# A three-layer interaction network: the last fold of x2 on VectorE, the gathers behind the folds over 15 tiles, and a new cut of layer 0's loads

**Profiler page.** The page is one execution under the profiler, slowest core; times in us unless marked ns, Lnnn a source line. Parts: engine busy times, 40 slices in busy tenths (PEclk is TensorE's granted clock), DMA queues, the critical chain, the costliest instruction groups (busy, mean ns, idle before and its releaser), DMA issues.

```text
span 1345.5 us, 21705 instructions
## 1 busy us (share of the span) xinstructions
PE 1266.1 (94%) x5782; PEld 984.9 (73%) x5782; DVE 1027.9 (76%) x3308; ACT 761.2 (57%) x2607; POOL 1091.3 (81%) x1088
## 2 busy tenths in 40 slices
PE   2289899999999999999999999999999999999998
PEld 2257676787768877688767877688776887778787
DVE  4068698778977788777877879777887878977883
ACT  2146565546655566555655566555665556655673
POOL 7658888888888888888888888888888887765573
PEclk9699999999999999999999999999999999999999
DMA  9542231322313142222313223131231314121000
GB/s 268 95 134 57 36 107 41 87 60 32 112 30 84 51 87 72 52 71 36 100 49 87 55 32 109 27 94 52 54 105 23 93 34 99 57 84 57 1 1 1
DMA packets 127371, 91.77 MB, mean 68 GB/s; under 512 B 84120, under 2 KB 89760, under 8 KB 126992
## 3 DMA queue, kind: packets, MB, share of 16 engines
q1 hardware_dynamic: 117012, 87.46, 24.5%
q0 software_dynamic: 9984, 2.58, 2.7%
q10 hardware_dynamic: 252, 0.34, 0.1%
HBM read 86.53 MB, written 3.81 MB: 67 GB/s over the span
## 4 chain that ended last, share of the span: by engine, by line
PE 74%; POOL 14%; DVE 6%; issue 4%; DMA 1%; ACT 1%; SPq 0%; POOLq 0%; DVEq 0%; ACTq 0%
PE y L532 17%; PE y L534 17%; PE y L533 17%; PE l L504 10%; POOL e_land L413 7%; PE tl L557 5%; PE gr L543 4%; POOL psum L430 4%; DVE acc L928 3%; POOL psum L434 2%; POOL total L439 1%; PE tl L578 1%; DVE pairs L879 1%; PE gr L495 1%; DMA x0p<-x_scratch 1%
## 5 line engine op out<-in xcount | busy, mean ns | idle before, releaser
L748 ACT ACTIVATE prods<-y,e_sc 128x128 f32<-128x128 f32 x2048 | 585.6, 376 | 501.0 <-PE y L534 314.5
L928 DVE SCALAR_TENSOR_TENSOR acc<-y,e_sc,acc 128x128 f32<-128x128 f32 x2688 | 738.5, 342 | 163.6 <-PE y L534 161.4
L532 PE MATMUL y<-w1hi,x1hi 128*128 128x512 f32 (+1 forms) x1280 | 582.7, 455 | 18.1 <-DVE acc L928 13.9
L534 PE MATMUL y<-w1hi,x1lo 128*128 128x512 f32 (+1 forms) x1280 | 495.8, 387 | 0.0
L533 PE MATMUL y<-w1lo,x1hi 128*128 128x512 f32 (+1 forms) x1280 | 495.1, 387 | 0.0
L430 POOL TENSOR_TENSOR psum<-psum,prods 128x512 f32<-128x512 f32 x256 | 348.7, 1362 | 97.3 <-ACT prods L748 70.1
L413 POOL DMA_INDIRECT e_land<-in_tbl,ids_sb x312 | 308.2, 988 | 88.6 <-issue 63.5
L532 PEld LDWEIGHTS y<-w1hi,x1hi 128*128 128x128 f32 x1280 | 241.4, 189 | 103.7 <-issue 24.9
L533 PEld LDWEIGHTS y<-w1lo,x1hi 128*128 128x128 f32 x1280 | 241.5, 189 | 69.7 <-issue 28.5
L534 PEld LDWEIGHTS y<-w1hi,x1lo 128*128 128x128 f32 x1280 | 240.3, 188 | 49.4
L504 PE MATMUL l<-pairs,w0t 128*128 128x512 f32 x384 | 196.5, 595 | 0.0
(11 more groups left out here) (94 smaller groups left out, 593.0 us busy)
## 6 DMA issues: line engine op xcount, KB each, us to landing
x0s<-x_scratch SPq DMA_DIRECT2D x160, 256.0 KB, 3.3
x0r<-x_scratch SPq DMA_DIRECT2D x64, 252.0 KB
x0a<-x_scratch SPq DMA_DIRECT2D x32, 256.0 KB, 6.4
x0l<-x_scratch SPq DMA_DIRECT2D x180, 28.0 KB
e_land<-in_tbl,ids_sb POOLq DMA_INDIRECT x312
gram<-in_L_rec_W SPq DMA_DIRECT2D x2, 2496.0 KB, 12.7
x_scratch<-e_land SPq DMA_DIRECT2D x32, 104.0 KB
x0p<-x_scratch SPq DMA_DIRECT2D x32, 78.0 KB
```

Of the source, the lines that this page charges most:

```text
L532: pe.matmul(bank[:, 0:w], lhsT=hi, rhs=w1hi[:, cols], start=True, stop=False)
L534: pe.matmul(bank[:, 0:w], lhsT=lo, rhs=w1hi[:, cols], start=False, stop=True).then_inc(ready, 1)
L748: ins = act.activation(prods[:, e, j * H:(j + 1) * H], bank[:, j * H:(j + 1) * H], ACT.Copy, scale=e_sc[:, q % 2, d, k * JB + j:k * JB + j ...
L928: ins = dve.scalar_tensor_tensor(a, yj, x, a, ALU.mult, ALU.add)
```

**Starting point.**

| What | Number |
|---|---|
| Time, median of 3 runs (lowest to highest) | 1345.09 us (1344.73 to 1347.08) |
| Profiled execution: its own time, and its span | 1347.33 us, 1345.5 us |
| TensorE busy | 1266.1 us (94%) |
| GpSimd busy | 1091.3 us (81%) |
| VectorE busy | 1027.9 us (76%) |
| ScalarE busy | 761.2 us (57%) |
| One gather on GpSimd (line 413, 312 of them) | 988 ns |
| One add of prods into psum4 (line 430, 256 of them) | 1362 ns |
| Idle VectorE ahead of a tile's first multiply-add (line 923), waiting for GpSimd's total | 65.1 us |
| VectorE's sums of W0 in the setup (line 844): 48 of them, from 15.63 us on | 4.87 us |
| Last gather of the first batch starts | 50.49 us |

**Computes.**

```python
e = jnp.stack([tbl_f[ids[:, f]] for f in range(39)], axis=1)     # X0: (1024, 39, 16)
Xi, res = e, []
for W, b in ((W0, b0), (W1, b1), (W2, b2)):                       # 128 maps each
    Wr = W.reshape(128, 39, Xi.shape[1])
    Xi = jnp.einsum('hjk,bjd,bkd->bhd', Wr, e, Xi) + b[None, :, None]
    res.append(Xi.sum(axis=2))
h = jnp.concatenate([*res, dense_ctx], axis=1)                    # (1024, 400)
h = jnp.maximum(h @ W_top1 + b_top1, 0.0)
h = jnp.maximum(h @ W_top2 + b_top2, 0.0)
y = h @ W_top3
```

**Patch.** The last fold of tile n (x2t from total) moves from GpSimd to VectorE, at step 6 of tile n + 1, and GpSimd waits for it before it writes total again. A tile's gathers come after its folds, two or three in each of the tiles 9 to 15 (18 fields) and 0 to 7 (21 fields). In layer 0 the sixth full block now holds 6 fields with all 20 shifts, and the left-over pairs are the 20 of the last field, laid out in new rows of x0l. For the first chunk x0p is loaded first, and x0r goes by ScalarE's queue ahead of x0l.

```diff
--- before.py
+++ after.py
@@ -28,15 +28,19 @@
 
 
 J_WIDE, S_WIDE, T_WIDE = 32, 4, 5
-J_REST, S_REST = F - J_WIDE, 18
-S_LEFT = SHIFTS - S_REST
-N_LEFT = J_REST * S_LEFT
-LEFT_AT = (0, 32, 64)
+J_REST = F - 1 - J_WIDE
+N_LEFT = SHIFTS
 LEFT_CHUNKS = 2
+
+LEFT_UP, LEFT_LOW, LEFT_REM = (20, 104), (0, 40), (64, 84)
+
+LEFT_ROWS = (((0, 2), (64, 1)), ((40, 1), (84, 2)))
+LEFT_LOADS = 2 * sum(len(rows) for rows in LEFT_ROWS)
+
+LEFT_LOW_ROWS = (slice(0, 20), slice(32, 64))
 T_FULL = T_WIDE + 1
 T0 = T_FULL + 1
 W0_TILES = T_FULL + LEFT_CHUNKS
-LEFT_LOADS = 2 * LEFT_CHUNKS * len(LEFT_AT)
 FX = F + SHIFTS - 1
 WRAP = SHIFTS - 1
 ROW = B * D
@@ -60,7 +64,7 @@
 S_X1, S_XL = 32, 34
 S_ESC = 3
 
-S_GRAM = 6
+S_FOLD, S_GRAM = 6, 6
 DIAG_AT = {11: 0, 15: 1}
 
 DENSE_AT = (1, 2)
@@ -69,9 +73,10 @@
 TL_USES = 5
 
 PART = 13
-GATHERS = 3
-EARLY = 5
-EARLY_FIELDS = GATHERS * EARLY
+
+EARLY_AT = {9: 2, 10: 3, 11: 2, 12: 3, 13: 2, 14: 3, 15: 3}
+LATE_AT = {0: 3, 1: 2, 2: 3, 3: 2, 4: 3, 5: 3, 6: 3, 7: 2}
+EARLY_FIELDS = sum(EARLY_AT.values())
 STORES = 16 * 5
 
 
@@ -81,13 +86,10 @@
 
 def w0_places(s):
 
-    places = [(s // S_WIDE * P + s % S_WIDE, S_WIDE, 0, J_WIDE)]
-    if s < S_REST:
-        places.append((T_WIDE * P + s, S_REST, J_WIDE, J_REST))
-    else:
-        for c in range(LEFT_CHUNKS):
-            for at in LEFT_AT:
-                places.append(((T_FULL + c) * P + at + c * N_LEFT + s - S_REST, S_LEFT, J_WIDE, J_REST))
+    places = [(s // S_WIDE * P + s % S_WIDE, S_WIDE, 0, J_WIDE), (T_WIDE * P + s, SHIFTS, J_WIDE, J_REST)]
+    for c in range(LEFT_CHUNKS):
+        for at in (LEFT_UP[c], LEFT_LOW[c], LEFT_REM[c]):
+            places.append(((T_FULL + c) * P + at + s, 1, F - 1, 1))
     return places
 
 
@@ -267,13 +269,13 @@
         def x0_rows(row, q, *dims):
             return bass.AP(tensor=x0_dram.tensor, offset=x0_dram.offset + row * ROW + q * 512, ap=[*dims, [1, 512]])
 
-        def left_load(q, n):
-
-            n, c = divmod(n, LEFT_CHUNKS)
-            block, operand = divmod(n, 2)
-            at = LEFT_AT[block] + c * N_LEFT
-            row, step = ((J_WIDE, 0), (J_WIDE + S_REST, ROW))[operand]
-            return x0l[at:at + N_LEFT, operand, :], x0_rows(row, q + c, [ROW, J_REST], [step, S_LEFT])
+        def left_loads(q):
+
+            for c in range(LEFT_CHUNKS):
+                for at, times in LEFT_ROWS[c]:
+                    rows = slice(at, at + times * N_LEFT)
+                    yield x0l[rows, 0, :], x0_rows(F - 1, q + c, [0, times * N_LEFT])
+                    yield x0l[rows, 1, :], x0_rows(F - 1, q + c, [0, times], [ROW, N_LEFT])
 
         @block.sync
         def _(sp):
@@ -306,14 +308,14 @@
 
                 wait(sp, pairs_made, q * T_FULL)
                 for n, step in enumerate((0, ROW)):
-                    sp.dma_start(x0r[0:J_REST * S_REST, n, :], x0_rows(J_WIDE, q, [ROW, J_REST], [step, S_REST]))\
+                    sp.dma_start(x0r[0:J_REST * SHIFTS, n, :], x0_rows(J_WIDE, q, [ROW, J_REST], [step, SHIFTS]))\
                         .then_inc(b_loaded[T_WIDE], 16)
 
             def load_x0l(q):
 
                 wait(sp, left_made, q // LEFT_CHUNKS)
-                for n in range(LEFT_LOADS):
-                    sp.dma_start(*left_load(q, n)).then_inc(l_loaded, 16)
+                for to, source in left_loads(q):
+                    sp.dma_start(to, source).then_inc(l_loaded, 16)
 
             def load_x0p(q):
 
@@ -360,11 +362,10 @@
 
             sp.wait_ge(wtr, 2)
             sp.wait_ge(e_stored, STORES)
+            load_x0p(0)
             load_x0a(0)
             for t in range(T_WIDE):
                 load_x0s(0, t)
-            load_x0r(0)
-            load_x0p(0)
             load_x0a(1)
             load_x0p(1)
             for t in range(T_WIDE):
@@ -436,26 +437,26 @@
                     return
                 wait(pool, folded, 2 * n + 1)
                 wait(pool, macs, (n + 1) * MACS)
+
+                wait(pool, x2_ready, n)
                 pool.tensor_tensor(total[:, :], psum2[:, :], acc[:, n % 2, :, :].rearrange("p m h -> p (m h)"),
                                    ALU.add).then_inc(folded, 1)
-                wait(pool, folded, 2 * n + 2)
-                if n >= X2_SLOTS:
-                    pool.wait_ge(gr_ready, gram_use(n - X2_SLOTS) + 1)
-                pool.tensor_tensor(x2t[:, n % X2_SLOTS, :], total[:, 0:H], total[:, H:2 * H], ALU.add).then_inc(x2_ready, 1)
 
             for n in range(TILES):
                 i, u = divmod(n, TPB)
-                if u == TPB - EARLY and i + 2 < BT:
+                if u == min(EARLY_AT) and i + 2 < BT:
                     pool.wait_ge(ids_loaded, (i + 3) * 16)
                     pool.wait_ge(e_stored, (i + 2) * STORES)
                 add_banks(n)
-                if u >= TPB - EARLY and i + 2 < BT:
-                    for m in range(GATHERS):
-                        gather((u - TPB + EARLY) * GATHERS + m)
-                if i + 1 < BT:
-                    for f in range(EARLY_FIELDS + u * GATHERS, min(EARLY_FIELDS + (u + 1) * GATHERS, F)):
-                        gather(f)
                 finish_tile(n)
+                if u in EARLY_AT and i + 2 < BT:
+                    f = sum(m for v, m in EARLY_AT.items() if v < u)
+                    for m in range(EARLY_AT[u]):
+                        gather(f + m)
+                if u in LATE_AT and i + 1 < BT:
+                    f = EARLY_FIELDS + sum(m for v, m in LATE_AT.items() if v < u)
+                    for m in range(LATE_AT[u]):
+                        gather(f + m)
 
         @block.tensor
         def _(pe):
@@ -469,9 +470,9 @@
                     last_use = n_tr - 4
                     if 0 <= last_use < 2:
                         pe.wait_ge(w_hi, 3)
-                        pe.wait_ge(w_lo, 1)
+                        pe.wait_ge(w_lo, LEFT_CHUNKS)
                     elif 2 <= last_use < 2 + NB:
-                        pe.wait_ge(w_lo, last_use)
+                        pe.wait_ge(w_lo, LEFT_CHUNKS + last_use - 1)
                     elif last_use >= 0:
                         pe.wait_ge(w_hi, last_use + 2)
                     for t in range(g, min(g + 4, count)):
@@ -645,7 +646,7 @@
             for t in range(T0):
                 layer0(0, t)
             pe.wait_ge(w_hi, n_tr + 1)
-            pe.wait_ge(w_lo, 1 + NB)
+            pe.wait_ge(w_lo, LEFT_CHUNKS + NB)
             pe.wait_ge(bias_done, 2)
 
             for n in range(TILES):
@@ -784,8 +785,11 @@
 
             act.wait_ge(zeros_done, 6)
             act.wait_ge(e_stored, STORES)
-            for n in range(LEFT_LOADS):
-                act.dma_start(*left_load(0, n)).then_inc(l_loaded, 16)
+            for n, step in enumerate((0, ROW)):
+                act.dma_start(x0r[0:J_REST * SHIFTS, n, :], x0_rows(J_WIDE, 0, [ROW, J_REST], [step, SHIFTS]))\
+                    .then_inc(b_loaded[T_WIDE], 16)
+            for to, source in left_loads(0):
+                act.dma_start(to, source).then_inc(l_loaded, 16)
             copy_e_sc(0)
             round_left(0)
             round_x1(0)
@@ -845,10 +849,10 @@
 
 
             dve.wait_ge(w_hi, 3)
-            rows = slice(LEFT_AT[1], LEFT_AT[1] + LEFT_CHUNKS * N_LEFT)
-            dve.tensor_tensor(w0l[rows, :, :],
-                              y[1][rows, (T_FULL - 4) * P:(W0_TILES - 4) * P].rearrange("p (t h) -> p t h", h=H),
-                              w0l[rows, :, :].bitcast(F32), ALU.subtract).then_inc(w_lo, 1)
+            for c, rows in enumerate(LEFT_LOW_ROWS):
+                cols = slice((T_FULL - 4 + c) * P, (T_FULL - 3 + c) * P)
+                dve.tensor_tensor(w0l[rows, c, :], y[1][rows, cols], w0l[rows, c, :].bitcast(F32), ALU.subtract)\
+                    .then_inc(w_lo, 1)
             for g in range(NB):
                 dve.wait_ge(w_hi, 3 + g + 1)
                 cols = slice(g * JB * H, (g * JB + fields(g)) * H)
@@ -888,7 +892,7 @@
 
             def left_remainders(q):
                 dve.wait_ge(left_hi, q // LEFT_CHUNKS + 1)
-                rows = slice(LEFT_AT[2], LEFT_AT[2] + LEFT_CHUNKS * N_LEFT)
+                rows = slice(LEFT_REM[0], LEFT_REM[0] + LEFT_CHUNKS * N_LEFT)
                 dve.tensor_tensor(left_hl[rows, :], left[rows, :], left_hl[rows, :].bitcast(F32), ALU.subtract)\
                     .then_inc(left_lo, 1)
 
@@ -928,6 +932,12 @@
                         ins = dve.scalar_tensor_tensor(a, yj, x, a, ALU.mult, ALU.add)
                     ins.then_inc(macs, 1)
 
+            def fold(n):
+                dve.wait_ge(folded, 2 * n + 2)
+                if n >= X2_SLOTS:
+                    dve.wait_ge(gr_ready, gram_use(n - X2_SLOTS) + 1)
+                dve.tensor_tensor(x2t[:, n % X2_SLOTS, :], total[:, 0:H], total[:, H:2 * H], ALU.add).then_inc(x2_ready, 1)
+
             for t in range(T_FULL):
                 pair_products(0, t)
                 if t == T_FULL - 2:
@@ -949,6 +959,8 @@
```

(2 more changed lines are left out.)

**After the run.** New time over old: 0.9898, so faster.

The changed kernel takes 1332.75 us (1332.47 to 1332.94) against 1346.09 us beside it: a ratio of 0.9898, 95% interval 0.9886 to 0.991, so 13.3 us less. The profiled execution spans 1331.2 us against 1345.5 us. Lines of the program move: 430 is now 431 (adds of prods), 413 is 414 (gathers), 439 is 442 (total), 444 is 939 and on VectorE (the last fold), 543 is 544 (layer 2's products), 578 is 579 (TOP2, 16 matmuls of the tail, once a batch).

A forecast was written before the change was run, and what follows sets the result against it. TensorE sets the end, but GpSimd the pace in tiles with three gathers. From 1345 us it took 25 us for GpSimd, added 4 us for VectorE's folds and took 4 us for the start: 1320 us, between 1309 and 1334.

The forecast's parts named there:

- the 4 us taken off for VectorE: VectorE's 127 moved folds, near 0.35 us each: 4 us lost for those falling on its full tiles.
- GpSimd sets the pace: Tiles with three gathers: GpSimd restarts every 9.82 us without a pause, costing 3.5 us a batch.
- GpSimd leaves the path: Gather tiles: without the last fold GpSimd needs 9.36 us, below TensorE's 9.65 us; about 25 us gained together.
- the first 23 tiles: Tiles where TensorE has no tail work to hide gathers behind: some 6 us gained.
- the batch before the last interval: Part of the gain from GpSimd leaving the path, beside five batches at 3.5 us: about 2 us.
- the term of 3.5 us: Batches with gathers, 157.9 us against 154.4 us: 3.5 us gained in each of five.
- x0p first: Start of the kernel: layer 0 runs while other loads land, left rows arriving near 70: about 4 us gained.
- 110 more small sums: Left weights near 20 us: some 11 us more VectorE work, ending before the gathers, off the path.
- The danger it named: Mid-tile, GpSimd's total 0.2 us late in most tiles delays VectorE's banks, stalling TensorE: about 1350 us; chance of slower 0.05.

**Why the prediction was right in direction and about twice too large in gain.**

The main cause of the measured 13.3 us is that the last fold left GpSimd while the gathers were spread and put behind the folds. It takes all three: the changed kernel takes 1332.75 us; with only the fold back on GpSimd it takes 1358.3 us, with only the old numbers of gathers (three in each of tiles 11 to 15 and 0 to 7) 1345.7 us, with only the gathers ahead of the folds again 1372.19 us, where the kernel before takes 1346 to 1347 us. From one TOP2 (the tail's 16 matmuls, once a batch) to the next, a batch with gathers fell from 157.85 to 155.9 us, as GpSimd's lag shrank: ScalarE waited 96.6 us for its adds where it had waited 178.3 us, and TensorE's one long interval a batch took 9.61 us for 11.56 us. The new cut of layer 0's loads was not run alone; the interval without gathers, 154.37 us in both kernels, shows no price or gain of it there. The forecast was 1320 us, between 1309 and 1334 us. That the time lies inside this range, by 1.25 us, with two steps wrong (2 and 5 below), is in part luck: the 4 us taken off for VectorE, which show in no interval (4 below), made the room.

1. The prediction held that GpSimd sets the pace where tiles carry three gathers, at a price of 3.5 us a batch. The size of the loss was right: a batch takes 154.4 us where gathers have all but ended, in both kernels. That it is a pace of these tiles was not: from the second batch on, all but one of a batch's intervals between layer 2's products are the same with and without gathers, to 0.4 us, and the loss stands in that one, at the batch's end, which took 11.56 us before and takes 8.53 us without gathers.

2. It then held that a tile with three gathers would take 9.36 us, below the 9.65 us that TensorE needs, so that GpSimd leaves the path and all 3.5 us come back. This step failed, and cost 8 us of the forecast. 9.65 us is the mean of a batch, tail included; in the tiles that take the early gathers there is no tail, and TensorE needs 8.73 us. And a GpSimd tile with three gathers takes 9.6 to 11.0 us there, since its adds and gathers stretch while VectorE multiplies two X0 tiles. GpSimd still falls behind, and the interval at the batch's end is 9.61 us: 1.95 us a batch came back. (Six of the fifteen tiles carry two gathers, not five as the prediction counts; that moves no term.) Nor did less work on GpSimd in these tiles bring the rest: with two gathers in each of tiles 9 to 15 its lag went (ScalarE waited 22.7 us for its adds, not 96.6 us), and the kernel took 1357.32 us, because VectorE's folds and pair products then met GpSimd's adds and stood until they were through (1.63 us for 0.29 us, 2.23 us for 0.69 us).

3. It expected some 6 us in the first 23 tiles: from the start of layer 1 to the first TOP2 the time fell from 228.6 to 223.8 us, 4.8 us, although the first matmuls ran at a granted clock of 0.53. About right. The 2 us of "the batch before the last interval" came to nothing: all five intervals with gathers stand in the term of 3.5 us each already, and the one behind them is 154.37 us in both kernels.

4. It took off 4 us for VectorE, at about 0.35 us a fold. The fold took 473 ns on average, yet the interval without gathers shows no loss. The price is set by when the fold runs: with no add of GpSimd beside it the fold takes 0.29 us (the median of 127); ten folds that start in a tile's last gather stood through the next add as well and took 1.73 to 2.08 us. Run two steps later in the tile, the fold took 876 ns on average, and the kernel 1352.04 us.

5. It held that x0p first lets layer 0 run while the rest lands, and gains 4 us: wrong in sign. Layer 0's matmuls did start at 63.06 us, but the left rows landed at 76.2 and not near 70 us, and layer 1 started at 81.73 us for 79.52 us. With x0p first, SyncE no longer stood until 71.55 us for its transposes, and the second chunk's loads, asked for from 63.03 us on and not from 71.90 us, took the DMA engines from the left rows: with these loads held back until the left rows had landed, layer 1 started at 76.83 us and the kernel took 1327.17 us. The Trainium skill, DMA: Bandwidth & Descriptors, section Issuing engines are not separate DMA queues, says that loads of several engines end on the same 16 DMA engines and interleave; that run agrees, as the left rows then landed 3.8 us sooner. What the larger left rows (480 for 336 KB) cost by themselves was not measured.

6. It held that 110 more small sums stay off the path: TensorE waited 28.6 us for them instead of 20.6 us, 8 us more, while the gathers still ended at 52.65 us (52.78 before). Right.

7. The danger it named, VectorE waiting for GpSimd's total in the middle of a tile, is there (42.5 us in 34 waits) and does not reach TensorE: ahead of a bank's first matmul TensorE stood 2.5 us in all, 0.5 us of it for VectorE's acc (18.1 us and 13.9 us before). With the fold two steps later the waits are gone, and the kernel is 19.3 us slower.

The terms as they came out, in us by the two profiles: start +2.2 (forecast -4), first tiles -4.8 (-6), five batches -11.6 with the 1.8 of a lower clock before (-17.5), the rest -0.1 (-2 and +4); sum -14.3, and 13.3 between the medians.

**What to carry to other kernels.**

Compare an engine's work per tile with what the bounding engine needs in those very tiles, not with a mean over stages; a lag can show at one place, a batch's end here, and not where it arises. Before work moves from GpSimd to VectorE, look at which VectorE instructions read two SBUF tiles and what GpSimd does at that moment: a wait that puts such an instruction right behind a GpSimd instruction, with no add next, can be worth more than it costs. When one load is moved to the front, ask which later loads it sets free, and against which load of the first stage they will run.

**What was not expected of the hardware.**

A VectorE instruction with two SBUF inputs that starts within a GpSimd add was not slowed by a share but stood until the add ended: folds of 128x128 that take 0.29 us alone took 1.08 to 1.36 us where they started within an add and ended 0.14 to 0.16 us after it. Each of the 23 folds of the changed kernel that took over 0.34 us, and each of 102 with the fold two steps later, ended 0.14 to 0.17 us after an add. A gather does not do this by itself: in the changed kernel 32 folds start in a gather that has another gather behind it and take 0.27 to 0.29 us; ten of the twelve that start in a gather with an add behind it wait for the end of that add, 1.73 to 2.08 us. GpSimd pays as well: an add of 1.3 us took 1.62 us and a gather of 0.95 us took 1.55 us beside VectorE's products of 128x512. So four gathers fewer in tiles 9 to 15 of a batch, or a fold two steps later, each changed a kernel of 1333 us by 19 to 25 us, more than the whole change brought.
